# A selective-scan kernel: units in the order of the states over both halves of time, decays of 1,024 steps, y accumulated by transposes, and one product block moved to GpSimd

## What was changed

The units come in the order sequence, state, half of time. One Exp of 1,024 columns for each f makes the decays of both halves; the second recurrence of a state starts from the last column of the unit before it, and GpSimd's copies to `last` are gone. The state times C becomes the stationary operand of an accumulating transpose, so that y grows in four banks of PSUM with time on the partitions, and u times D is added by small matmuls in the units of the first eight states. At a sequence's end y is copied out, turned back and multiplied by the gate. The fourth product block is made by VectorE for even units and by GpSimd for odd ones. All four turns of delta times u come at the stage's start, and ScalarE copies one of them. The diff, cut to its core (blank lines left out):

```diff
...
-        SCAN = [(x_, c, n) for x_ in pair for c in range(NC) for n in range(N)]
+        SCAN = [(x_, c, n) for x_ in pair for n in range(N) for c in range(NC)]
+        SPANS = len(SCAN) // NC
...
-        dA = tok[:, 2:2 + RING, :]
-        def duT_number(p, l, q):
-            return (p * NL + l) * 2 * NC + q
+        dA = tok[:, :, :]
...
+        ysave = [[t[:, PAD:PAD + L] for t in (z if x_ == 0 else xn)] for x_ in pair]
+        def y_banks(c):
+            return ps[:, 2 * c:2 * c + 2, :]
...
+                    def odd_share(k):
+                        if k < len(SCAN):
+                            U = unit_number(p, l, k)
+                            x_, c, n = SCAN[k]
+                            b = BLOCKS - 1
+                            if n == 0:
+                                kept_du(pool, p, l, x_ * NC + c)
+                                pool.wait_ge(B_kept, p * NL + l + 1)
+                            after(pool, dBu_ready, U - DEEP)
+                            nc.gpsimd.tensor_scalar(dBu[:, k % DEEP, b * HF * P:(b + 1) * HF * P], duT[x_][c][:, b // 2, b % 2, :],
+                                                    BT[:, x_, c * BLOCKS + b, n:n + 1], None, ALU.mult).then_inc(odd_share_made, 1)
+                    odd_share(1)
+                    odd_share(3)
...
-                        if c == 0:
-                            nc.gpsimd.tensor_copy(last[:, :, n:n + 1], slot(hs, k)[:, :, BANK - 1:BANK]).then_inc(last_kept, 1)
                         pool.wait_ge(C_landed[k % DEEP], 16 * (U // DEEP + 1))
                         after(pool, y_added, U - RING)
                         nc.gpsimd.tensor_tensor(slot(hC, k), slot(hs, k),
                                                 Cn[:, k % DEEP, :].unsqueeze(1).broadcast_to([P, HF, BANK]), ALU.mult).then_inc(hC_ready, 1)
+                        if c == 1:
+                            odd_share(k + DEEP)
...
-                    def decays(k):
-                        U = unit_number(p, l, k)
-                        x_, c, n = SCAN[k]
-                        if U >= RING:
-                            act.wait_ge(h_ready, HF * (U - RING + 1))
-                        if (c, n) == (0, 0) and x_ == 1:
+                    def decays(j, f):
+                        if j >= SPANS:
+                            return
+                        x_, _, n = SCAN[NC * j]
+                        if j == 0:
+                            act.wait_ge(dve_done, at(dve_of, p, f"delta{f}{l}0"))
+                        elif n == 0:
                             act.wait_ge(delta1_ready, (p * NL + l + 1) * HF)
-                        for f in range(HF):
-                            act.activation(slot(dA, k)[:, f, :], delta[x_][:, f, c * BANK:(c + 1) * BANK], ACT.Exp,
-                                           scale=A_s[:, l, f, n:n + 1]).then_inc(dA_ready, 1)
+                        if j == 0 and l == 0:
+                            act.wait_ge(stored[f], 16 * p + 16)
+                        U = unit_number(p, l, NC * (j - 1)) - 1
+                        if U >= 0:
+                            act.wait_ge(h_ready, HF * U + f + 1)
+                        act.activation(dA[:, (j % 2) * HF + f, :], delta[x_][:, f, :], ACT.Exp,
+                                       scale=A_s[:, l, f, n:n + 1]).then_inc(dA_ready, 1)
+                    def keep_first_du():
+                        act.wait_ge(du_turned, (p * NL + l) * 2 * NC + 2)
+                        act.activation(duT[0][1].rearrange("p f b d -> p f (b d)"), ps[:, 2:4, :], ACT.Copy).then_inc(du_kept, 1)
+                    def keep_y(x_, c):
+                        k = SCAN.index((x_, c, N - 1))
+                        act.wait_ge(y_added, unit_number(p, l, k) + 1)
+                        act.activation(ysave[x_][c], y_banks(c), ACT.Copy).then_inc(act_done, 1)
                     def scan():
+                        decays(0, 0)
+                        decays(0, 1)
+                        keep_first_du()
                         products(0)
+                        products(1)
+                        products(2)
                         for k in range(len(SCAN)):
-                            decays(k)
-                            if k + 1 < len(SCAN):
-                                products(k + 1)
+                            decays(k // NC + 1, k % NC)
+                            products(k + 3)
+                            if k >= 2 and SCAN[k - 2][0] == 0 and SCAN[k - 2][2] == N - 1:
+                                keep_y(*SCAN[k - 2][:2])
+                        keep_y(1, 0)
+                        act.wait_ge(y_added, unit_number(p, l, len(SCAN)))
+                        act.activation(ysave[1][1][:, 0:BANK], ps[:, 2, :], ACT.Copy).then_inc(act_done, 1)
...
-                def project_out(l):
-                    for x_ in pair:
-                        pe.wait_ge(dve_done, at(dve_of, p, f"gated{NC - 1}{l}{x_}"))
-                        for c in range(NC):
-                            for f in range(HF):
-                                ins = nc.tensor.matmul(ps[:, 4 * x_ + c, :], woT[:, l, f, :], u[x_][:, f, c * BANK:(c + 1) * BANK],
-                                                       start=(f == 0), stop=(f == HF - 1))
+                def turn_back(l, x_, c, bank):
+                    for b in range(BLOCKS):
+                        for f in range(HF):
+                            at_ = (b * HF + f) * P
+                            ins = nc.tensor.transpose(ps[:, bank + f, b * P:(b + 1) * P], ysave[x_][c][:, at_:at_ + P], ident[:, :])
+                    ins.then_inc(pe_done, 1)
+                def project_out(l, x_, c):
+                    for f in range(HF):
+                        ins = nc.tensor.matmul(ps[:, 4 + 2 * x_ + c, :], woT[:, l, f, :], u[x_][:, f, c * BANK:(c + 1) * BANK],
+                                               start=(f == 0), stop=(f == HF - 1))
+                    if c == NC - 1:
...
-                        pe.wait_ge(share_made, U + 1)
+                        if SCAN[k][1] == 0:
+                            pe.wait_ge(share_made, U // NC + 1)
+                        else:
+                            pe.wait_ge(odd_share_made, U // NC + 1)
...
-                def start_y(l, x_, c):
-                    for f in range(HF):
-                        nc.tensor.matmul(ps[:, 2 + f, :], Ddiag[:, l, f, :], u[x_][:, f, c * BANK:(c + 1) * BANK], start=True, stop=False)
+                def add_y(l, k):
+                    x_, c, n = SCAN[k]
+                    if n == 0 and x_ == 0:
+                        kept_du(pe, p, l, NC + c)
+                    if n == 0 and x_ == 1:
+                        pe.wait_ge(act_done, at(act_of, p, f"kept{c}{l}0"))
+                    after(pe, hC_ready, unit_number(p, l, k))
+                    for b in range(BLOCKS):
+                        for f in range(HF):
+                            ins = nc.tensor.matmul(y_block(c, b, f), slot(hC, k)[:, f, b * P:(b + 1) * P], ident[:, :], is_transpose=True,
+                                                   start=n == 0 and b % 2 == f == 0, stop=n == N - 1 and b % 2 == f == 1)
+                    ins.then_inc(y_added, 1)
+                def add_u(l, k):
+                    x_, c, n = SCAN[k]
+                    if n < BLOCKS * HF:
+                        b, f = divmod(n, HF)
+                        t = c * BANK + b * P
+                        nc.tensor.matmul(y_block(c, b, f), u[x_][:, f, t:t + P], Ddiag[:, l, f, :], start=False, stop=False)
+                def y_block(c, b, f):
+                    return ps[:, 2 * c + b // 2, ((b % 2) * HF + f) * P:((b % 2) * HF + f + 1) * P]
                 def scan(l):
-                    for k, (x_, c, n) in enumerate(SCAN):
-                        U = unit_number(p, l, k)
-                        if n == 0 and k > 0:
-                            turn_product(k + FRONT)
-                            before = SCAN[k - 1]
-                            pe.wait_ge(dve_done, at(dve_of, p, f"gated{before[1]}{l}{before[0]}"))
-                            start_y(l, x_, c)
-                        after(pe, hC_ready, U)
-                        for f in range(HF):
-                            ins = nc.tensor.matmul(ps[:, 2 + f, :], ident[:, :], slot(hC, k)[:, f, :], start=False, stop=n == N - 1)
-                        ins.then_inc(y_added, 1)
-                        if n > 0 or k == 0:
-                            turn_product(k + FRONT)
-                        if n == 4 and k // N + 1 < 2 * NC:
-                            turn_du(k // N + 1)
...
+                    for k in range(len(SCAN)):
+                        if k == len(SCAN) - 2:
+                            pe.wait_ge(h_ready, HF * (unit_number(p, l, k) + 1))
+                            turn_back(l, 0, 0, 4)
+                        if k == len(SCAN) - 1:
+                            pe.wait_ge(h_ready, HF * (unit_number(p, l, k) + 1))
```

(140 more changed lines are left out.)

## What the kernel has to compute

```python
def step(h, inp):
    d_t, B_t, C_t, u_t = inp
    dA = jnp.exp(d_t[..., None] * A)
    h = dA * h + (d_t * u_t)[..., None] * B_t[:, None, :]
    y = jnp.einsum('bdn,bn->bd', h, C_t)
    return (h, y)
...
return jnp.moveaxis(ys, 0, 1) + u * D
...
y = y * jax.nn.silu(res)
return y @ Wo.T + bo
```

## Baseline

| what | value |
|---|---|
| median of three runs | 1474.7 us (1472.71 to 1475.24) |
| the profiled execution's own time | 1472.93 us |
| its span | 1471.1 us |
| mean granted TensorE clock | 0.958 |
| PE busy | 1324.0 us, 90% |
| DVE busy | 1129.1 us, 77% |
| ACT busy | 1024.8 us, 70% |
| POOL busy | 909.0 us, 62% |
| first stage, first recurrence to last multiplication by C | 86.88 to 270.13 us |

### One profiled run, no edit

The page is one execution under the profiler, slowest core; times in us unless marked ns, Lnnn a source line. Parts: engine busy times, 40 slices in busy tenths (PEclk is TensorE's granted clock), DMA queues, the critical chain, the costliest instruction groups (busy, mean ns, idle before and its releaser), DMA issues.

```text
span 1471.1 us, 16302 instructions
## 1 busy us (share of the span) xinstructions
PE 1324.0 (90%) x5376; PEld 817.8 (56%) x5376; DVE 1129.1 (77%) x1351; ACT 1024.8 (70%) x1784; POOL 909.0 (62%) x574
## 2 busy tenths in 40 slices
PE   5879999978999987999986999999599999789997
PEld 3345655435555536777632565553355555467774
DVE  3589999658999947856554999996599998487563
ACT  3678988467888854555466988875688986555554
POOL 1168888326889845565502888880388888545652
PEclk9989999988999997999998999999799999889998
DMA  5112222012232310000001232320133322000000
GB/s 157 33 50 87 97 90 94 15 33 58 89 96 88 94 36 0 1 1 0 1 29 32 83 90 94 94 72 0 32 86 94 93 87 72 0 1 1 1 1 29
DMA packets 52006, 77.60 MB, mean 53 GB/s; under 512 B 6257, under 2 KB 18514, under 8 KB 51922
## 3 DMA queue, kind: packets, MB, share of 16 engines
q1 hardware_dynamic: 51922, 76.56, 17.4%
HBM read 73.92 MB, written 2.62 MB: 52 GB/s over the span
## 4 chain that ended last, share of the span: by engine, by line
PE 56%; POOL 24%; DVE 8%; ACT 7%; issue 4%; SPq 0%; DMA 0%; POOLq 0%; DVEq 0%; ACTq 0%
POOL hs L429 22%; PE ps L866 19%; PE ps L757 14%; PE ps L709 7%; PE ps L774 3%; PE ps L811 2%; PE ps L789 2%; PE ps L692 2%; PE ps L742 2%; DVE hs L1054 2%; POOL last L425 2%; ACT dBu L464 1%; ACT dBu L466 1%; PE ps L858 1%; PE ps L672 1%
## 5 line engine op out<-in xcount | busy, mean ns | idle before, releaser
L429 POOL TENSOR_TENSOR hs<-hs,work 128x1024 f32<-128x1024 f32 x256 | 607.9, 2376 | 65.4 <-DVE hs L1054 56.6
L757 PE MATMUL ps<-hs,ident 128*128 128x512 f32 x1024 | 491.9, 605 | 15.4 <-POOL hs L429 15.3
L551 ACT ACTIVATE tok<-work,A_s 128x512 f32<-128x512 f32 x512 | 341.6, 714 | 76.5 <-DVE hs L1054 67.4
L540 ACT ACTIVATE dBu<-sp,BT 128x256 f32<-128x256 f32 x768 | 330.9, 494 | 36.0 <-DVE sp L1026 36.0
L709 PEld LDWEIGHTS ps<-ident,dBu 128*128 128x128 f32 x2048 | 239.9, 142 | 143.7 <-issue 115.9
L1054 DVE TENSOR_TENSOR_SCAN hs<-tok,ps 128x512 f32<-128x512 f32 x256 | 298.3, 1207 | 25.6 <-PE ps L709 17.5
L1054 DVE TENSOR_TENSOR_SCAN hs<-tok,last,ps 128x512 f32<-128x512 f32 x256 | 313.4, 1266 | 5.1 <-PE ps L709 4.6
L709 PE MATMUL ps<-ident,dBu 128*128 128x128 f32 x2048 | 268.2, 274 | 12.9 <-ACT dBu L540 11.3
L434 POOL TENSOR_TENSOR glo<-dBu,ghi 128x512 fp32r<-128x512 f32 x144 | 189.3, 1315 | 143.4 <-ACT ghi L607 143.4
L757 PEld LDWEIGHTS ps<-hs,ident 128*128 128x128 f32 x1024 | 177.1, 191 | 167.2 <-issue 134.5
L866 PE MATMUL ps<-xhi,w_parts 128*128 128x512 f32 x576 | 195.6, 421 | 2.5 <-ACT dBu L615 2.2
(11 more groups left out here) (146 smaller groups left out, 1249.6 us busy)
## 6 DMA issues: line engine op xcount, KB each, us to landing
work<-C_rows SPq DMA_DIRECT2D x256, 256.0 KB, 3.1
tok<-in_L_attn_x SPq DMA_DIRECT2D x4, 512.0 KB, 5.3
w_s<-in_L_ffn_w SPq DMA_DIRECT2D x2, 1024.0 KB, 9.0
out<-tok SPq DMA_DIRECT2D x4, 512.0 KB, 3.4
dBu<-in_L_attn_in_proj_w SPq DMA_DIRECT2D x1, 512.0 KB
C_rows<-hs SPq DMA_DIRECT2D x8, 64.0 KB, 1.9
w_s<-in_L_ffn_sw SPq DMA_DIRECT2D x3, 128.0 KB, 4.4
dBu<-in_L_attn_out_proj_w SPq DMA_DIRECT2D x1, 256.0 KB
```

The source lines that it names most:

```text
L429: nc.gpsimd.tensor_tensor(slot(hC, k), slot(hs, k), Cn[:, k % DEEP, :].unsqueeze(1).broadcast_to([P, HF, BANK]), ALU.mult).then_inc(hC_rea ...
L540: act.activation(dBu[:, k % DEEP, b * HF * P:(b + 1) * HF * P], duT[x_][c][:, b // 2, b % 2, :], ACT.Copy, scale=BT[:, x_, c * BLOCKS + b, ...
L551: act.activation(slot(dA, k)[:, f, :], delta[x_][:, f, c * BANK:(c + 1) * BANK], ACT.Exp, scale=A_s[:, l, f, n:n + 1]).then_inc(dA_ready, 1)
L757: ins = nc.tensor.matmul(ps[:, 2 + f, :], ident[:, :], slot(hC, k)[:, f, :], start=False, stop=n == N - 1)
```

## On the chip

Change in run time: +1.4%.

The changed kernel takes 1494.51 us (median of 4 runs, 1493.99 to 1494.98), the kernel before 1474.97 us. The ratio is 1.0135, with a 95% interval of 1.0119 to 1.0151: slower by 19.5 us. The profiled execution spans 1492.3 us at a mean clock of 0.951.

A forecast was written before the change was run, and what follows sets the result against it. GpSimd was to become the bound at 2.70 us a unit, 177 us a stage, 6 us less; longer starts and ends left a net 1.5 us a stage, 6 us over four: 1469 us, range 1446 to 1500.

The forecast's parts named there:

- What bounds the loop before: Scan stage before the change: VectorE sets the pace, some 185 us for 64 units, with TensorE close behind.
- TensorE falls to about 2.3 us a unit: Changed scan loop: TensorE is left with two sets of turns and small matmuls, about 2.3 us a unit.
- a falling clock: TensorE in the changed kernel: turns alone could lower its clock, but it stayed at 1.00 when they were its only work.
- GpSimd becomes the bound: Changed scan loop: GpSimd sets the pace at 2.70 us a unit, above VectorE's about 2.6 us.
- The block takes 0.5 us: GpSimd's 256-column product block in half of the units: estimated 0.5 us, between 0.228 and 0.594 us.
- 2.70 us a unit with small gaps: Changed scan loop on GpSimd: 2.376 + 0.25 us and small gaps a unit, about 175 us with fill and drain.
- What is given back outside the loops: Stage ends and starts: about 1 us later start and about 3.5 us more at the end of each stage.
- The strongest way to the other side: Scan loop: GpSimd's block takes 0.8 us, or GpSimd and VectorE block each other; 2.85 us a unit, about 1505 us.

## Afterwards

### Why the prediction was wrong

The prediction was 1469 us, faster, with a range of 1446 to 1500 us; the kernel took 1494.5 us, slower by 1.35%: inside the range, but on the other side. The main cause of the slowdown is the product block given to GpSimd: it takes 0.92 us in every pair of units on the engine that then has no idle time (busy for 80.00 of 80 us inside the stage). With all these blocks left on VectorE and the rest of the change kept, the kernel took 1440.5 us, 2.4% less than before (1475.0 us). So the block costs 54.0 us more on GpSimd than on VectorE, and the rest of the change brings 34.4 us.

- **What bounds the loop before.** The prediction named VectorE, with TensorE close behind, by adding up busy times. That was wrong: the kernel before without VectorE's fourth block took 1467.8 us, only 7 us less. TensorE, busy for 78.9 of 80 us, is nearer: in the kernel with y added by matmuls the same TensorE work took 5.19 us a pair of units without a gap, and a pair took 5.72 us in the kernel before. The rest is waiting between the engines, GpSimd among them, and how they share it was not tried. The sum of VectorE's rows, 185 us in a loop of 183.3, misled: rows of consecutive instructions overlap by some hundredths of a microsecond, and a block's row holds waiting too.
- **TensorE falls to about 2.3 us a unit.** Right, and a little more: it was busy for 59.1 of 80 us, 2.1 us a unit. The prediction held a falling clock for possible but dismissed it, as the clock had stayed at 1.00 in the first instructions of a stage before. In the changed kernel it did fall there: to 0.50 from 88 to 90 us and again near 99 us, each time after stretches in which TensorE was busy for 0.7 of 2 us. It is not the main cause, since the kernel with all blocks on VectorE, 2.4% faster than the one before, shows the same two falls. The Trainium skill, "TensorE: Matmul & The Clock Gate", Part 4 (PE-mode transpose), says that for transpose-mode work the full clock does not engage, since it does not count as PE-busy in the same way. This kernel disagrees: in the loop transposes are nearly all of TensorE's work, and the granted clock is 1.00 from 104 us to the end of the first stage at 273 us.
- **GpSimd becomes the bound.** Right: it was busy for 80.00 of 80 us.
- **The block takes 0.5 us. This is the step that failed.** It was estimated between the 2-column copy (0.228 us) and a quarter of the two-input multiplication of 1,024 columns (0.594 us), as if one input could not cost more than two. It took 0.923 us: 0.42 us more in each of 128 pairs, 54 us. (That the two kernels above also differ by 54.0 us is chance: that one compares GpSimd with VectorE, this one with the estimate.) Four forms of the block, one in each stage, showed a single-input multiplication of 256 columns at 0.85 us with a constant and 0.92 us with a factor per partition, and the two-input form at 0.61 us; the pair of units was 4.69 us plus the block's duration each time, within 0.02 us. The Trainium skill, "GPSIMD Engine Reference", section 4.1 (Engine selection), calls one-input work there roughly line-rate. The runs here disagree: the same block took 0.92 us on GpSimd and 0.33 us on VectorE where nothing held it, and each column more cost GpSimd 2.48 ns.
- **2.70 us a unit with small gaps.** Mis-sized the other way. The prediction had 2 x 2.376 + 0.5 us and 0.15 us of gaps, 5.40 us a pair; with 4.69 us plus a block of 0.5 us it would have been 5.19 us. There are no gaps, and rows overlap. By luck this hid 27 us of the 54 us, so the loops came out at 184.5 us a stage in the mean in place of 177. Of these 184.5 us, 4.8 are not in the 64 units at their mean pace but in filling and in the first units, where the prediction had 4.2.
- **What is given back outside the loops.** About right: 1 us at the start and 3.5 us at the end of a stage were forecast, 18 us in all. Measured were 1.3 to 2.2 us at the starts, 3.0 us at the ends of three stages and 4.7 us at the third, and 20.4 us in all outside the loops. Part of that is a lower clock, which the forecast did not have: 0.50 throughout the third stage's start, and 0.91 in the mean at its end.
- **The strongest way to the other side.** The prediction named it: a block of 0.8 us, a unit of 2.85 us and 1505 us. That is what happened in kind. The block was dearer still, 0.92 us, and the unit took 2.81 us because the rows overlap.

What the wrong block time hid is how much the rest of the change could give. With the odd units' block on ScalarE, which had the room (67.4 of 80 us busy in the changed kernel, 79.3 with the block), a pair took 5.02 us and the kernel 1433.9 us, 2.8% less than before. Undoing the transposes in the kernel with all blocks on VectorE gave 1455.1 us, with TensorE at 80.00 of 80 us. So the order, long decays and early turns are worth about 20 us, and the transposes 15 us on top. How the 20 us divide between order, decays and turns was not tried, and neither was the earlier kernel with GpSimd's block alone.

### What to carry to other kernels

When a change moves work to an engine that it also makes the bound, the duration of that one instruction is the forecast: here 128 pairs of units carry it, so each 0.1 us of it is 13 us of the whole. If no row shows the operation in that form on that engine, take the range wide enough to hold a cheap and a dear form, and do not bound one input by two. A busy share near 98% does not name the bound: VectorE had it in the changed kernel, with a block stretched from 0.33 to 0.92 us, and leaving that block out shortened a pair by 0.05 us only. Take the work away, or change its length, and see whether the time follows.

### What the runs showed of the hardware

- On GpSimd a multiplication of 128x256 float32 took 614 ns with two tensors as inputs (one broadcast), 850 ns with a constant and 922 ns with a factor per partition. The two-input form, which computes the same here, is the cheapest for 256 columns. In the changed kernel the first two blocks took 0.93 us each, from 86.15 us on, with VectorE idle, so VectorE is not what makes them long.
- VectorE's single-input multiplication of 128x256 float32 takes 0.31 to 0.33 us when GpSimd is idle. When it starts while GpSimd's multiplication is running, it ends no sooner than about 0.15 us after that one's end. In the changed kernel's timeline at the start of the first stage:

```profile
95.56 2.36 POOL L448 TENSOR_TENSOR hs<-hs,work 128x1024 f32<-128x1024 f32 x1 [2.00 <-DVE hs L1140]
...
96.50 1.56 DVE L1125 TENSOR_SCALAR dBu<-sp,BT 128x256 f32<-128x256 f32 x1
```

  GpSimd ends at 97.92 us and VectorE's block at 98.06 us. The recurrences, with one input in PSUM, kept 2.33 and 2.45 us for two, with GpSimd at work or not. Why it waits is not shown.
- Accumulating float32 transposes of 128x128 ran at the same 0.13 us each as plain ones (8 in 1.04 to 1.09 us), and eight of them replace two float32 matmuls of 512 columns (four rows in the profile), which hold TensorE for 1.72 us (201.12 to 202.84 us in the run with y added by matmuls). At the lower clock 16 plain ones took 3.39 us, 0.21 us each.
